# Softmax attention over 16 heads: head pairs in a loop, or written out with each pair's first steps placed in the pair ahead

**Profiler page.** How to read it: one execution, slowest core, us unless ns; L and a number is a source line. 1 busy time by engine, 2 the same in 40 slices (tenths; PEclk the granted TensorE clock), 3 DMA queues, 4 the chain that set the end, 5 groups by cost and what they waited for, 6 DMA issues and landing times.

```text
span 2560.6 us, 43237 instructions
## 1 busy us (share of the span) xinstructions
PE 2289.3 (89%) x14192; PEld 1996.7 (78%) x14192; DVE 1700.9 (66%) x3984; ACT 1234.4 (48%) x2328; POOL 415.7 (16%) x301
## 2 busy tenths in 40 slices
PE   4999969889999999999999999999999939999991
PEld 4888848668777877877877877877877828999991
DVE  5444467777767767767767767767767775677772
ACT  3111133255545545555555555555555523577760
POOL 3000022120010010010010010010000034555545
PEclk7777779989999999999999999999999979999996
DMA  6000000000000000000000000000000002466653
GB/s 202 1 0 0 0 15 19 22 17 1 1 19 1 1 19 1 1 19 1 1 19 1 1 19 1 1 19 1 1 2 1 1 35 86 135 220 202 204 181 107
DMA packets 71722, 100.90 MB, mean 39 GB/s; under 512 B 6224, under 2 KB 62288, under 8 KB 71504
## 3 DMA queue, kind: packets, MB, share of 16 engines
q1 hardware_dynamic: 68432, 89.79, 11.1%
q0 software_dynamic: 3072, 8.43, 1.0%
HBM read 79.77 MB, written 18.43 MB: 38 GB/s over the span
## 4 chain that ended last, share of the span: by engine, by line
issue 49%; PE 37%; POOL 5%; DVE 4%; DMA 2%; SPq 2%; ACT 1%; POOLq 0%; DVEq 0%; ACTq 0%
PE bank L1780 29%; PE bank L1904 3%; POOL part L820 1%; PE bank L1885 1%; DMA wo<-in_w_o_dram 1%; PE bank L1911 1%; POOL wkq_lo L841 1%; PE bank L2162 1%; SPq L623 1%; POOL wkq_hi L649 1%; DVE xrow L935 1%; DVE stats L896 1%; SPq L515 1%; DMA wmod<-in_wmod_dram 0%; POOL wo L850 0%
## 5 line engine op out<-in xcount | busy, mean ns | idle before, releaser
L1728 ACT ACTIVATE pT_hi<-bank 128x512 fp32r<-128x512 f32 (+3 forms) x640 | 327.2, 534 | 386.0 <-PE bank L2162 384.6
L1369 DVE TENSOR_TENSOR pT_lo<-bank,pT_hi 128x512 fp32r<-128x512 f32 (+3 forms) x640 | 378.4, 608 | 129.3 <-ACT pT_hi L1728 117.7
L1700 ACT ACTIVATE prob<-prob,nmax 128x1024 f32<-128x1024 f32 (+7 forms) x384 | 343.0, 895 | 89.4 <-DVE nmax L1357 89.0
L1349 DVE TENSOR_SCALAR_CACHE_REDUCE prob<-bank 128x512 f32<-128x512 f32 (+2 forms) x576 | 322.5, 595 | 1.4 <-PE bank L1780 1.4
L2162 PE MATMUL bank<-ident,prob 128*128 128x128 f32 x2176 | 320.6, 272 | 0.0
L2162 PEld LDWEIGHTS bank<-ident,prob 128*128 128x128 f32 x2176 | 265.3, 140 | 56.4
L1780 PE MATMUL bank<-pT_hi,V_hi 128*128 128x512 f32 (+3 forms) x640 | 262.0, 409 | 29.9 <-DVE pT_lo L1369 29.5
L1780 PE MATMUL bank<-KT_hi,QT_hi 128*128 128x512 f32 (+3 forms) x640 | 259.2, 405 | 29.1 <-DVE prob L1349 23.8
L1780 PE MATMUL bank<-KT_hi,QT_lo 128*128 128x512 f32 (+3 forms) x640 | 234.9, 367 | 0.0
L1780 PE MATMUL bank<-pT_hi,V_lo 128*128 128x512 f32 (+3 forms) x640 | 234.4, 366 | 0.0
L1780 PE MATMUL bank<-KT_lo,QT_hi 128*128 128x512 f32 (+3 forms) x640 | 234.4, 366 | 0.0
(11 more groups left out here) (328 smaller groups left out, 5411.7 us busy)
## 6 DMA issues: line engine op xcount, KB each, us to landing
raw_gu<-in_gu_dram SPq DMA_DIRECT2D x48, 704.0 KB, 4.6
raw_dn<-in_down_dram SPq DMA_DIRECT2D x24, 640.0 KB, 4.2
rows<-blank SPq DMA_DIRECT2D x1, 5934.0 KB, 30.1
xg<-rows SPq DMA_DIRECT2D x23, 258.0 KB, 4.8
answers<-ys SPq DMA_DIRECT2D x23, 256.0 KB, 4.8
wmod<-in_wmod_dram SPq DMA_DIRECT2D x2, 1536.0 KB, 9.4
x<-in_x_dram SPq DMA_DIRECT2D x4, 512.0 KB, 8.8
wkq<-in_w_k_dram SPq DMA_DIRECT2D x16, 128.0 KB, 2.5
```

Source lines behind the costliest of these rows:

```text
L1349: ins = dve.tensor_scalar(p[:, at0 + c * CH:at0 + c * CH + n], b[:, 0:n], 1.0, LOWEST, ALU.mult, ALU.max, accum_out=p[:, at0 + width + c:a ...
L1369: dve.tensor_tensor(pT_lo[:, s, r0:CH], bank[S_RING + s][:, r0:CH], pT_hi[:, s, r0:CH].bitcast(F32), ALU.subtract).then_inc(s_plo, 1)
L1700: return act.activation(p, p, ACT.Exp, bias=nmax[:, q, r:r + 1], accum_out=rsum[:, half, q, r:r + 1])
L1728: act.activation(pT_hi[:, s, r0:CH], bank[S_RING + s][:, r0:CH], ACT.Copy).then_inc(s_phi, 1)
```

**Starting point.**

- time, median of 3 runs: 2566.63 us (2558.98 to 2579.39)
- time of the profiled execution: 2562.34 us
- its span: 2560.6 us
- TensorE matmul busy: 2289.3 us (89%)
- TensorE weight load busy: 1996.7 us (78%)
- VectorE busy: 1700.9 us (66%)
- ScalarE busy: 1234.4 us (48%)
- GpSimd busy: 415.7 us (16%)
- mean granted TensorE clock: 0.934
- instructions: 43237

**Computes.**

```python
k = jnp.einsum('ihd,bpd->biph', W_K, x)
q = jnp.einsum('ihd,bpd->biph', W_Q, x)
v = jnp.einsum('ihd,bpd->biph', W_V, x)
scores = jnp.einsum('biph,biqh->biqp', k, q)
mask = jnp.tril(jnp.ones((pos, pos), dtype=x.dtype))
masked = scores * mask - jnp.float32(10000000000.0) * (1.0 - mask)
attn = jax.nn.softmax(masked / jnp.sqrt(jnp.float32(d_head)), axis=-1)
z = jnp.einsum('biqp,biph->biqh', attn, v)
z_flat = jnp.transpose(z, (0, 2, 1, 3)).reshape(b, pos, -1)
out = jnp.einsum('df,bqf->bqd', W_O, z_flat)
```

**Modification.** The loop over pairs is gone from TensorE, VectorE, ScalarE and GpSimd; heads are numbered 0 to 15 and all steps of all pairs stand in one list. In that list Q(n,0), K(n,0), Q(n,1), S(n,0), Q(n,2) and V(n,0) of the next pair's first head n stand among the last steps of the pair ahead (heads a and b). S(n,0) shares a line with T(b,3), and V(n,0) has its place behind T(b,3) in a line of its own. The SyncE loads keep their loop. Counters that were a loop register plus a constant are constants.

```diff
-        ORDER = [[("K", 0, 0)], [("Q", 0, 0)], [("Q", 0, 1)],
-                 [("V", 0, 0), ("S", 0, 0)], [("Q", 0, 2)],
-                 [("T", 0, 0), ("S", 0, 1)], [("Q", 0, 3)], [("Z", 0, 0)],
-                 [("T", 0, 1), ("S", 0, 2)], [("Q", 1, 0)], [("O", 0, 0)], [("Z", 0, 1)],
-                 [("T", 0, 2), ("S", 0, 3)], [("K", 1, 0)], [("Q", 1, 1)], [("O", 0, 1)], [("Z", 0, 2)],
-                 [("T", 0, 3), ("S", 1, 0)], [("Q", 1, 2)], [("O", 0, 2)], [("Z", 0, 3)],
-                 [("T", 1, 0), ("S", 1, 1)], [("Q", 1, 3)], [("O", 0, 3)], [("Z", 1, 0)],
-                 [("T", 1, 1), ("S", 1, 2)], [("O", 1, 0)], [("Z", 1, 1)],
-                 [("T", 1, 2), ("S", 1, 3)], [("O", 1, 1)], [("Z", 1, 2)],
-                 [("T", 1, 3)], [("O", 1, 2)], [("Z", 1, 3)], [("O", 1, 3)]]
+        def order_of_heads():
...
+            for a in range(0, H1, 2):
+                b, n = a + 1, a + 2
+                if a == 0:
+                    for step in (("K", a, 0), ("Q", a, 0), ("Q", a, 1)):
+                        line(step)
+                    line(("V", a, 0), ("S", a, 0))
+                    line(("Q", a, 2))
+                    line(("T", a, 0), ("S", a, 1))
+                    line(("Q", a, 3))
+                    line(("Z", a, 0))
+                line(("T", a, 1), ("S", a, 2))
...
+                line(("T", b, 1), ("S", b, 2))
+                if n == H1:
...
+                else:
+                    for step in (("Q", n, 0), ("O", b, 0), ("Z", b, 1)):
+                        line(step)
+                    line(("T", b, 2), ("S", b, 3))
+                    for step in (("K", n, 0), ("Q", n, 1), ("O", b, 1), ("Z", b, 2)):
+                        line(step)
+                    line(("T", b, 3), ("S", n, 0))
+                    for step in (("Q", n, 2), ("O", b, 2), ("Z", b, 3), ("V", n, 0)):
+                        line(step)
+                    line(("T", n, 0), ("S", n, 1))
+                    for step in (("Q", n, 3), ("O", b, 3), ("Z", n, 0)):
+                        line(step)
+            return lines
...
                 steps = {"K": keys, "Q": queries, "V": values, "S": scores, "T": turned, "Z": head_out, "O": outputs}
-                with pe.Fori(0, H1 // 2) as i:
-                    rounds_of = lambda per: i * per
-                    for turn_, per in ((work_s, PAIR_WORK), (pt, 2 * HEAD_PT), (z, 2 * NC_), (rows, 2 * NT)):
-                        turn_.enter(i, per)
-                    for line in ORDER:
-                        take(steps, line)
-                for turn_ in (work_s, pt, z, rows):
-                    turn_.leave(H1 // 2)
+                for line in ORDER:
+                    take(steps, line)
```

VectorE and ScalarE lose their loops in the same way. GpSimd waits for the same steps as before ahead of each split, now by constants:

```diff
-                    used(PAIR_WORK)
+                    used(pair, "O", 1, NC_ - 1)
                     split(wo_hi[:, :, :], wo_lo[:, :, :], wo[:, :, :], 8)
 
-                split_pair(0, lambda work: None)
-                with pool.Fori(0, H1 // 2 - 1) as i:
-                    split_pair(i + 1, lambda work: pool.wait_ge(s_full, i * PAIR_WORK + work))
+                for pair in range(H1 // 2):
+                    split_pair(pair)
```

More of the change, by code:

```diff
@@ L398, in two_blocks, with line @@
         S_RING = 3
-        HEAD_WORK = 2 * NC_ + TC * sum(range(1, NC_ + 1)) + NT // 2
-        PAIR_WORK = NT // 2 + 2 * HEAD_WORK
         PAIR_SPLIT, PAIR_LOADS = 10, 7 * 16
-        HEAD_PT = sum(TC * (q + 1) for q in range(NC_))
         PT_RING, Z_BANK = 3, 6
-        ORDER = [[("K", 0, 0)], [("Q", 0, 0)], [("Q", 0, 1)],
[9 rows of a table removed]
+        def order_of_heads():
+            lines = []
+            def line(*steps):
+                lines.append(list(steps))
+            for a in range(0, H1, 2):
[9 more added lines that the diff above has]
+                line(("T", a, 1), ("S", a, 2))
+                for step in (("Q", b, 0), ("O", a, 0), ("Z", a, 1)):
+                    line(step)
+                line(("T", a, 2), ("S", a, 3))
+                for step in (("K", b, 0), ("Q", b, 1), ("O", a, 1), ("Z", a, 2)):
+                    line(step)
+                line(("T", a, 3), ("S", b, 0))
+                for step in (("Q", b, 2), ("O", a, 2), ("Z", a, 3)):
+                    line(step)
+                line(("T", b, 0), ("S", b, 1))
+                for step in (("Q", b, 3), ("O", a, 3), ("Z", b, 0)):
+                    line(step)
+                line(("T", b, 1), ("S", b, 2))
+                if n == H1:
+                    for step in (("O", b, 0), ("Z", b, 1)):
+                        line(step)
+                    line(("T", b, 2), ("S", b, 3))
+                    for step in (("O", b, 1), ("Z", b, 2), ("T", b, 3), ("O", b, 2), ("Z", b, 3), ("O", b, 3)):
+                        line(step)
+                else:
+                    for step in (("Q", n, 0), ("O", b, 0), ("Z", b, 1)):
+                        line(step)
+                    line(("T", b, 2), ("S", b, 3))
+                    for step in (("K", n, 0), ("Q", n, 1), ("O", b, 1), ("Z", b, 2)):
+                        line(step)
+                    line(("T", b, 3), ("S", n, 0))
+                    for step in (("Q", n, 2), ("O", b, 2), ("Z", b, 3), ("V", n, 0)):
+                        line(step)
+                    line(("T", n, 0), ("S", n, 1))
+                    for step in (("Q", n, 3), ("O", b, 3), ("Z", n, 0)):
+                        line(step)
+            return lines
@@ L417, in two_blocks @@
+        ORDER = order_of_heads()
         IN_ORDER = [step for line in ORDER for step in line]
         EXP_MOST = 2 * CH
-        INVERSES = 2 * sum(1 + (row_width(q, TC - 1) > EXP_MOST) for q in range(NC_))
         SOONER = 5
@@ L448, in work_of @@
             return {"K": NC_, "Q": 1, "V": NT // 2, "S": TC * (q + 1), "T": 0, "Z": 0, "O": TC // 2}[what]
-        def work_behind(n):
-            return sum(work_of(what, q) for what, _, q in IN_ORDER[:n])
-        assert work_behind(len(IN_ORDER)) == PAIR_WORK and PAIR_WORK % S_RING == 0
+        AFTER, behind = {}, 0
+        for line_ in ORDER:
+            behind += sum(work_of(what, q) for what, _, q in line_)
+            AFTER.update({step: behind for step in line_})
         m_tiles = [[(f * P, min(P, F - f * P)) for f in range(-(-F // P))] for F in F_L]
@@ L830, in _, with used, split_pair @@
                                    base=0, pattern=[[-1, P]], channel_multiplier=1).then_inc(s_neg, 1)
-                after = {(what, j, q): work_behind(n + 1) for n, (what, j, q) in enumerate(IN_ORDER)}
-                def split_pair(pair, used):
+                def used(pair, what, j, q):
+                    if pair:
+                        pool.wait_ge(s_full, AFTER[what, 2 * (pair - 1) + j, q])
+                def split_pair(pair):
                     at = pair * PAIR_SPLIT
@@ L841, in split @@
                         pool.tensor_tensor(lo, raw, hi.bitcast(F32), ALU.subtract).then_inc(s_split, 1)
-                    used(max(after["V", 0, 0], after["S", 0, 0]))
+                    used(pair, "V", 0, 0)
                     split(wv_hi[:, :, :], wv_lo[:, :, :], wv[:, :, :], 0)
                     for j in range(2):
-                        used(after["Q", j, NC_ - 1])
+                        used(pair, "Q", j, NC_ - 1)
                         c = slice(2 * j * DH, (2 * j + 2) * DH)
@@ L1380, in outputs @@
                 def outputs(j, q):
-                    dve.wait_ge(s_exp, ROWS_BY[j, q] + rounds_rows())
+                    dve.wait_ge(s_exp, ROWS_BY[j, q])
                     first = next(r for r in range(TC + 1) if r == TC or row_width(q, r) > EXP_MOST)
@@ L1407, in softmax_attention @@
                 steps = {"K": keys, "Q": queries, "V": values, "S": scores, "T": turned, "Z": head_out, "O": outputs}
[L1408 to L1413, removed]
-                    for line in ORDER:
-                        take(steps, line)
-                for turn in (work_s, pt, added, rows, z, his, inverses):
-                    turn.leave(H1 // 2)
+                for line in ORDER:
+                    take(steps, line)
                 dve.wait_ge(s_free, work_s.at() + S_RING)
@@ L2106, in keys @@
                 def keys(j, q):
-                    pe.wait_ge(s_split, rounds_of(PAIR_SPLIT) + 4 + 2 * j)
+                    at = j % 2
+                    pe.wait_ge(s_split, j // 2 * PAIR_SPLIT + 4 + 2 * at)
                     for c in range(NC_):
@@ L2110, in keys @@
                         for k in range(KB):
-                            ins = three(b[:, :], [w[:, k, 2 * j * DH:(2 * j + 1) * DH] for w in (wkq_hi, wkq_lo)],
+                            ins = three(b[:, :], [w[:, k, 2 * at * DH:(2 * at + 1) * DH] for w in (wkq_hi, wkq_lo)],
                                         [a[:, k, c * CH:(c + 1) * CH] for a in h], k == 0, k == KB - 1)
@@ L2122, in queries @@
                     for k in range(KB):
```

(16 more changed lines are left out.)

**Estimate beforehand.** TensorE was taken to bound the kernel; 1.7 + 2.5 + 1.7 + 1.6 = 7.5 us a boundary over seven boundaries gave 52 us saved, hence 2514 us, with a range of 2494 to 2545 us.

**After the run.** New time over old: 0.9846, so faster.

The changed kernel takes 2527.55 us (median of 4 runs, 2521.59 to 2541.75) against 2569.95 us for the kernel before (median of 4, 2558.98 to 2579.39). The ratio is 0.9846 with a 95% interval of 0.9809 to 0.9884: faster by 1.5%, 42.4 us between the medians.

A forecast was written before the change was run, and what follows sets the result against it.

The forecast's parts named there:

- TensorE sets the pace, so only the ends of the pairs can give anything: Pair loop: TensorE is busy 178.61 of 191 us a pass, so gain comes only where one pair meets the next.
- The stand of 2.2 to 2.6 us ahead of the keys: TensorE behind the last output projection: an idle time of 2.5 us, taken for the loop's turn, goes at each boundary.
- The last output projection waits 1.7 us for zT_lo: End of each pair: a query projection placed ahead of the last output projection fills its 1.7 us wait.
- The clock dips to 0.72 over 6 us: TensorE after the gap between pairs: the lowered clock costs 1.7 us a boundary and recovers once the gap goes.
- The values, apart from the first scores: Next pair's value projections: run alone between two attention products, they lose their V_lo stall, saving 1.6 us a boundary.
- Nothing is taken back: Each boundary: the forecast sum added four savings and subtracted nothing for new waits caused by the new order.
- The rival: Each boundary: VectorE and ScalarE load and slower code supply open over 11 us of waits, about 2592 us; no separate chance.

**Why the prediction was right.**

It said 2514 us (2494 to 2545); measured are 2527.55 us. Direction, range and the main terms held, but the saving came out as 42.4 us instead of 52. Two terms were off, one counted too large and one left out; a gain inside the pairs that the sum did not have made up for part of them. In the steps below a boundary is the place where one pair of heads ends and the next begins, b is the last head of a pair and n the first of the next, T is the step with the attention product, and the attention's time is taken from its first key projection to its last output projection. The steps:

- *TensorE sets the pace, so only the ends of the pairs can give anything.* Right in the main. The seven boundaries carried most of the 42.4 us by which the attention fell from 1524.3 to 1481.9 us. About 0.8 us a pair came from inside the pairs, which the prediction did not have: written out, VectorE, ScalarE and GpSimd keep TensorE waiting less (its waits for VectorE's additions to x fell from 5.3 to 1.8 us over the attention, in the change and with the pairs written out alone; in the pass looked at they were as short when only those three engines were written out).
- *The stand of 2.2 to 2.6 us ahead of the keys is the turn of the loop, though the profile names the GpSimd split.* Right, and this is the main cause of the measured outcome. With the pairs written out in the old order, and nothing else changed, the attention took 1495.3 us: 29.0 of the 42.4 us. Of these 29.0 us, 16.8 are the stand itself, about 4.4 the clock that fell less behind it, and the rest comes from inside the pairs. With every engine but TensorE written out the stand stayed and the attention took 1521.7 us; there the branch that turns TensorE's loop lasted 3.45 to 3.82 us each of the seven times it jumped back, and 76 ns the last time, when it fell through. It is not the branch as such: a loop of two short passes added at each boundary of the written-out kernel, whose branch lasted 0.21 to 0.34 us when it jumped back, cost nothing (1495.1 us). Each of the seven long turns goes with one instruction block moved by DMA; that the turn waits for this block is argued, not shown.
- *The last output projection waits 1.7 us for zT_lo (VectorE's split of the attention output), and work put ahead of it fills that time.* Right. With the pairs written out and the next keys alone put there, the attention fell from 1495.3 to 1477.4 us, and the whole kernel took 2526.6 us, as much as the full change.
- *The clock dips to 0.72 over 6 us and that goes with the gap: 1.7 us.* Right in size: before, the granted clock over the 10 us ahead of the values was 0.83 at all seven boundaries, 1.7 us each, and in the changed kernel it is 1.00 at all. It was too simple in the cause, as it expected the fall to go with the stand of the loop. The 1.8 us wait for zT_lo alone, with the loop gone, still brought it at five boundaries of seven; it went for good only when that wait was filled too.
- *The values, apart from the first scores, save 1.6 us a boundary.* This is the term that was mis-sized. The wait for V_lo (VectorE's split of the values) is real and goes (5.8 to 0.7 us over the attention), but it never cost 1.6 us. In the kernel before, the wait seen at 1877.14 us comes behind this matmul:

```profile
1876.13 0.28 PE L1780 MATMUL bank<-KT_hi,QT_lo 128*128 128x256 f32 x1
```

The next matmul starts 1.01 us behind it, where such matmuls start 0.12 us apart without a wait, so 0.9 us were lost. And the scores have to be done elsewhere. The values with the scores took 14.38 us and the values alone take 11.58, while the scores, now beside T(b,3), lengthen that step from 17.81 to 20.20 us: 2.80 - 2.39 = 0.4 us a boundary. Undoing this part alone in the changed kernel cost 0.9 us a boundary (1488.4 us), as T(b,3) without the scores then waits 1.7 us for its first pT_lo instead of 1.0.
- *Nothing is taken back.* The sum had no term for this, and there is one. One more projection now stands ahead of T(b,2), one of queries, and one ahead of T(n,1), an output projection. VectorE has both that and the projection that was there before to clear ahead of the first pT_lo (its split of the transposed probabilities) of these steps: ahead of T(b,2) its additions begin 0.3 us behind the step's start instead of 0.4 us ahead of it. The two steps take 22.97 us instead of 22.34 and 16.09 instead of 15.55 (both against the kernel written out in the old order): 1.2 us a boundary, seen as 14 more waits for pT_lo.

The sum by what was measured is then, for a boundary, 1.7 + 2.4 + 1.7 + 0.4 - 1.2 = 5.0 us, and with the 0.8 us inside the pair 5.8, against 6.06 measured. What the change does beyond its two useful parts, writing out and covering the wait for zT_lo, loses 1.2 - 0.4 = 0.8 us a boundary by these terms, and 4.5 / 7 = 0.6 us by the attention times of the change (1481.9 us) and of the kernel with the keys alone moved (1477.4 us).

The rival, that early work and longer code would open over 11 us of new waits a boundary, came to 1.2 us of it. No slower supply of the written-out code showed: in the whole attention with the pairs written out, every wait of TensorE ends with a result of VectorE.

**What to carry to other kernels.**

A long hardware loop on the engine that sets the pace cost a stand of 1.9 to 2.7 us at every turn here, and such a stand can carry the name of whatever other engine happened to end something then; if no wait ahead of the next instruction needs that engine, suspect the turn, and look at the record of the loop's own branch: 3.4 to 3.9 us here where it jumped back over a pass, 76 ns where it fell through. First look for the one instruction that waits with nothing ahead of it, and put one independent block there: here that block gave as much as a full interleaving. Where steps are pulled apart, count a stall in the mixed stretch as gain only after taking off the time that the moved step needs at its new place, and the eviction that it puts ahead of its new neighbour.

**What the runs showed of the hardware that was not expected.**

- A stand of 1.8 us in front of TensorE did not bring the same clock each time: with the pairs written out in the old order the stretch behind it had a granted clock of 1.00 (2.4 GHz) at two boundaries and 0.83 to 0.88 at five, where for a part of it the clock was at its lower level of 1.2 GHz. A kernel that differs from it only in a short loop had 1.00 at the same two, the first and the fifth. With 1.7 us and the turn of the loop close together it fell at all seven boundaries of the kernel before, but at six of seven when only TensorE kept its loop (1.00 at the first). In the three kernels with neither it was 1.00 at all seven. What decides it, these runs don't show.
- A short loop on TensorE (two passes, two waits) was not visible at all, while a turn over a whole pair left it idle for 1.9 to 2.7 us. The branch of the short loop lasted 0.21 to 0.34 us where it jumped back and 76 ns where it fell through, that of the long one 3.4 to 3.9 us and 76 ns. The Trainium skill ("Advanced Engine Details and Errata", section "Control Flow Timing") gives about 51 ns for a plain branch and about 108 ns for a compare and branch. Only the branch that falls through is within that figure here; for one that jumps back, the measured times decide.
- The code ahead of the attention, the same in all kernels, took 527 to 545 us. The granted clock over it was 0.80 in the kernel before, which reached the attention at 526.9 us, and 0.77 in the kernel with values and scores together, which reached it at 544.6 us. Over the seven profiled executions this spread is 18 us, against 6 us for the code behind the attention; so the attention was measured by itself. Why the clock there differs from run to run, these runs don't show.
- Left open: that the long branch waits for a fetch is argued from the block moved in each stand, from the length of its record and from the short loop that is free, not shown by a run that changes the fetch alone. In the stand looked at, the block took 1.0 us and had landed 1.4 us before the branch ended.
